# Second attention: a unit's second piece of mixed scores moves ahead of the second group of weight products on TensorE

**Profiler page.** One profiled execution on the slowest core, in us unless ns is written; L12 is line 12 of the kernel. 1 busy time (PEld: TensorE's weight loads), 2 busy tenths in 40 slices (PEclk: granted clock), 3 DMA queues, 4 the chain that ended last, 5 costly groups with the idle time before them and its releaser, 6 DMA issues. The chain is left out here.

```text
span 3032.9 us, 55107 instructions
## 1 busy us (share of the span) xinstructions
PE 2215.7 (73%) x15932; PEld 1169.4 (39%) x15932; DVE 2021.6 (67%) x7931; ACT 1687.0 (56%) x3681; POOL 896.9 (30%) x3431
## 2 busy tenths in 40 slices
PE   2699969766777776776576996795677677677765
PEld 1233331243444444444342333322344444444453
DVE  4367624379888987879325774243978888888881
ACT  2167722226777877877222775212367877777751
POOL 2000000005666654545020000000166665544430
PEclk7789968856788888887687998696567888888878
DMA  2300010122333333431222001111223334434302
GB/s 73 91 1 1 0 53 5 71 64 80 90 94 110 113 112 102 119 103 41 85 75 63 1 0 30 28 56 42 67 80 87 110 107 114 117 107 115 93 5 102
DMA packets 182202, 212.91 MB, mean 70 GB/s; under 512 B 75497, under 2 KB 155513, under 8 KB 181113
## 3 DMA queue, kind: packets, MB, share of 16 engines
q1 hardware_dynamic: 181912, 209.56, 24.6%
HBM read 112.40 MB, written 96.99 MB: 69 GB/s over the span
## 5 line engine op out<-in xcount | busy, mean ns | idle before, releaser
L1486 PE MATMUL pc<-mix,ex 128*128 128x128 f32 (+2 forms) x2560 | 509.1, 342 | 441.8 <-ACT aT L1597 225.3
L1486 PEld LDWEIGHTS pc<-mix,ex 128*128 128x128 f32 (+2 forms) x2560 | 376.9, 218 | 681.9 <-DVE mix L1762 249.6
L1466 PE MATMUL pb<-dots,kron_pre 128*128 128x116 f32 (+40 forms) x784 | 380.4, 606 | 57.3 <-DMA dots<-dots_dram 56.5
L614 ACT ACTIVATE pt<-st 128x512 f32<-128x512 f32 x512 | 296.7, 602 | 174.9 <-PE st L542 168.6
L636 DVE TENSOR_REDUCE mx<-sm 128x1 f32<-128x1024 f32 x256 | 306.9, 1219 | 121.8 <-PE sm L527 111.6
L1560 ACT ACTIVATE junk<-xs,bound 128x212 bf16<-128x212 f32 (+44 forms) x416 | 336.7, 809 | 26.3 <-POOL bound L1361 25.7
L1597 ACT COPY aT<-pc 68x128 f32<-68x128 f32 (+4 forms) x704 | 233.0, 337 | 148.0 <-PE pc L1486 145.7
L1722 DVE MAX8 seg<-wk 128x8 f32<-128x26 f32 (+61 forms) x1664 | 243.3, 222 | 0.0
L1572 ACT ACTIVATE below<-xs,bound 128x212 bf16<-128x212 f32 (+25 forms) x208 | 168.4, 810 | 123.0 <-POOL bound L1361 96.1
L1542 ACT COPY dstage<-pa 128x72 f32<-128x72 f32 (+24 forms) x200 | 144.5, 725 | 162.7 <-PE pa L1447 160.6
L1685 DVE TENSOR_SCALAR_CACHE_REDUCE wk<-xs,bound 128x212 f32<-128x212 f32 (+25 forms) x208 | 170.2, 856 | 94.6 <-POOL bound L1361 94.2
(11 more groups left out here) (284 smaller groups left out, 3635.2 us busy)
## 6 DMA issues: line engine op xcount, KB each, us to landing
qT_dram<-qT SPq DMA_DIRECT2D x2, 4096.0 KB
qg<-qT_dram SPq DMA_DIRECT2D x64, 128.0 KB, 6.0
at_dram<-ostage SPq DMA_DIRECT2D x32, 256.0 KB, 6.5
mixed_out<-at_dram SPq DMA_DIRECT2D x16, 512.0 KB, 10.0
qsp<-qk_parts SPq DMA_DIRECT2D x6, 768.0 KB
ksp<-qk_parts SPq DMA_DIRECT2D x6, 768.0 KB
dots_dram<-dstage SPq DMA_DIRECT2D x16, 249.0 KB
dots_dram<-dstage SPq DMA_DIRECT2D x16, 241.0 KB
```

The costliest lines, as they stand in the source:

```text
L614: nc.scalar.activation(pt[:, kt, :], st[:, kt % 2, :], ACT.Exp).then_inc(st_free, 1)
L1466: mm = nc.tensor.matmul(pb[:, n % 2, 0:c1 - c0], kron_pre[:].rearrange("p h i -> p (h i)"), dots[:, t % 3, c0:c1], start=True, stop=not end)
L1486: mm = nc.tensor.matmul(pc[0:rows, b, m * P:(m + 1) * P], ex[:, p % 2, j, first_of[kb]:first_of[kb] + rows], mix[:, j, :], start=True, sto ...
```

**Old kernel.**

| | before |
|---|---|
| time, median of 3 runs | 3021.35 us (3017.48 to 3045.21) |
| profiled execution: its time / its span | 3034.58 us / 3032.9 us |
| TensorE matmul busy | 2215.7 us, 73% |
| VectorE busy | 2021.6 us, 67% |
| ScalarE busy | 1687.0 us, 56% |
| GpSimd busy | 896.9 us, 30% |
| mean granted TensorE clock | 0.813 |

**Task.**

```python
dots = jnp.einsum('bhid,bhjd->bhij', q, k) * QK_SCALE
dots = jnp.einsum('hg,bgij->bhij', W_pre_th, dots)        # heads mixed: "blend"
dots = jnp.where(causal[None, None], mask_value, dots)
vk = jax.lax.top_k(dots, TOPK)[0][..., -1:]               # TOPK = 64
dots = jnp.where(dots < vk, mask_value, dots)
attn = jax.nn.softmax(dots, axis=-1)
attn = jnp.einsum('hg,bgij->bhij', W_post_th, attn)       # mixed again and turned: "back"
out = jnp.einsum('bhij,bhjd->bhid', attn, v)              # "weigh"
```

**Modification.** In each iteration's list on TensorE, the second pieces of pair i + 3 stand between group 0 and group 1 of the first unit's weight products, where they stood behind group 1. The third pieces stand ahead of group 0 of the second unit, where they stood behind it. No instruction is added or removed, and the lists of the other engines are as they were.

```diff
                         for i in range(-3, PR + 1):
                             tiles = tiles_at(i)
-                            back(i - 1, 0, 0, 2)
+                            back(i - 1, 0, 0, 1)
                             blend(i + 3, (2, 3))
+                            back(i - 1, 0, 1, 2)
                             for tile in tiles[:1]:
                                 scores(*tile)
                             back(i - 1, 0, 2, 4)
+                            blend(i + 3, (4, 5))
                             back(i - 1, 1, 0, 1)
-                            blend(i + 3, (4, 5))
                             for tile in tiles[1:2]:
                                 scores(*tile)
                             back(i - 1, 1, 1, 4)
```

**After the run.** Faster: a run takes 0.61% less time than it did.

| | before | after |
|---|---|---|
| time, median | 3026.27 us (16 runs, 3012.79 to 3047.77) | 3010.69 us (16 runs, 2995.02 to 3031.19) |
| ratio after / before | | 0.9939, 95% interval 0.9914 to 0.9963 |
| profiled execution: time / span | 3034.58 / 3032.9 us | 3004.85 / 3003.2 us |
| TensorE, VectorE, ScalarE, GpSimd busy | 2215.7, 2021.6, 1687.0, 896.9 us | 2210.2, 2018.2, 1690.0, 898.7 us |
| mean granted TensorE clock, profiled execution | 0.813 | 0.820 |

The kernel is faster by 0.6%: the ratio compares the means, which lie 18.6 us apart (11 to 26 by the interval); the medians lie 15.6 us apart. That is small, but clear of noise. Busy times stay nearly as they were, so the gain is in the waits.

A forecast was written before the change was run, and what follows sets the result against it. No single engine is full where the change acts; VectorE and ScalarE take turns. Of a 21 us ceiling most is absorbed, leaving 0.4 us for each of 16 iterations, 6 us: predicted 3015 us, range 2998 to 3028.

The forecast's parts named there:

- The piece comes 1.3 us earlier, 21 us for 16 iterations: After a TensorE value block, the second piece starts at about 1347.6 instead of 1348.9; 21 us is the ceiling.
- ScalarE gains only the gather wait, 0.32 us, because the score tile has the same work ahead of it: Behind a value block, ScalarE already waits 1.99 us for TensorE's score tile; only the 0.32 us gather wait is filled.
- Most of it is absorbed, so 0.4 us for each of 16 iterations: VectorE arrives earlier at a bound it already waits for, 2.02 us in one iteration; 6 us gained in all.
- No change in the other iterations: TensorE idles about 0.3 us for the piece's buffer, but ScalarE takes the first copy only at 1284.38: no loss expected.
- The other side: the group reaches ScalarE late, 33 us lost: Group behind two blends reaches ScalarE late in all 66 iterations, 0.5 us each: 3054 us; slower by over 1%: 0.04.

**Why the prediction was right, and where its sum was too small.**

The prediction said 3015 us in a range of 2998 to 3028 and "within 1%"; the median is 3010.69 us and the ratio 0.9939. The place and the direction were right, the gain was larger than forecast: 6 us said, 18.6 us measured (11 to 26). That the time came within 4 us of the forecast is partly luck: the forecast started from the median of three runs, 3021.35 us, and the median of sixteen is 3026.27. The 16 executions after also had a slightly higher granted clock of TensorE than 31 others of the kernel before, which goes with about 6 us; what the trace shows at the place of the change is 15.5 us, 13.4 with the lengths of the value blocks themselves set aside.

**The main cause of the outcome.** In the iteration after a block of value products VectorE stands still until the second piece of scores comes, and the piece stood behind a group of weight products (about 1.0 us), which itself waited 0.32 us for a copy of the block's result. With the piece ahead of that group VectorE takes it 1.48 us earlier after the block that was traced. With the new order in those 16 iterations alone, the two stretches in which second pieces exist (pair 28 to 63 of each batch) got 13.0 us shorter, of 15.5 us with the whole change; with the new order everywhere else, 3.2 us.

**The piece comes 1.3 us earlier, 21 us for 16 iterations.** Right in the main: 1.48 us was measured at one block, a little more than the 1.3, and 13.0 us came out for the 16, below the 21.

**ScalarE gains only the gather wait, 0.32 us, because the score tile has the same work ahead of it.** Nearly right: it stages the tile 0.48 us earlier. But ScalarE also waited for VectorE's mask, 13.7 us in the first batch's stretch, and that wait fell to 4.6 us. The prediction did not count this way from VectorE's lateness to ScalarE. What it is worth isn't shown: before the same instruction ScalarE's wait for the search bound rose from 25.8 to 46.4 us.

**Most of it is absorbed, so 0.4 us for each of 16 iterations.** This is the term that was too small. It rested on one row, a wait of 2.02 us for the search bound in one iteration of the wider pairs (53 to 54), and was applied to all. The waits that the prediction gave for the whole stretch (23.0 us for pieces, 23.2 for the bound) came from 1100 to 1410 us, which leaves out pairs 29 to 42. Among the wider pairs it is true: that same wait grew to 3.02 us, and from pair 44 to 60, with the change made only there, 5.5 us less waiting for pieces stood against 6.0 us more for the bound. For the narrower pairs it isn't: from pair 32 to 44 VectorE, the busiest engine there, waited 22.2 us for pieces and 0.3 us for the bound, so the gain met hardly any other wait at first. A new one grew all the same: with the whole change 15.0 us less for pieces stood there against 10.6 more for the bound, and the 12 iterations got 5.1 us shorter.

Runs on parts of the change give the sizes. With the new order only after the four narrower blocks of each batch, the three iterations of the first batch that follow the last three of these blocks waited 4.0 us less for pieces and 0.8 us more for the bound, and got 3.5 us shorter; from pair 28 to 44 the two batches got 8.2 us shorter once the length of the value blocks themselves is set aside, 1.0 us for each of the 8 iterations instead of 0.4. After the wider blocks alone it was 5.5 us, of which 2.5 lie in an iteration that got as much shorter in a run where it was not changed; the other 3.0 are 0.4 us each, as forecast. Halving ScalarE's exponentials points the same way: it took 21.9 us off the wider part of the two stretches and 1.2 us off the narrower, so there ScalarE hardly sets the pace. Each figure comes from one profiled execution, so the sizes are rough.

**No change in the other iterations.** Wrong as a statement, nearly right in the sum. Where pairs are just wide enough for two pieces, VectorE waited for both of them in plain iterations too (those that follow no value block), and the new order took such an iteration from 13.8 to 13.1 us. With the new order in plain iterations alone that gain was lost again at the next value block, where the iteration grew from 13.8 to 15.3 us. With the whole change it is even these that got shorter: from pair 32 to 44 the nine plain iterations took 4.1 us less in each batch, and the three behind a block 1.0 us less in the one and 0.4 more in the other. So the gain is one of the whole cycle of four iterations; the order after the block is what it needs, not where it has to show.

**The other side: the group reaches ScalarE late, 33 us lost.** It does reach it late: ScalarE's wait for weight products rose from 21.5 to 39.9 us in the first batch. No loss of that kind shows: with the new order in plain iterations alone the two stretches got 3.2 us shorter, not longer. ScalarE's next work is to stage the score tile, which has the same work ahead of it on TensorE in either order; that wait fell from 45.6 to 7.0 us. Some 18 us of the wait just moved one instruction up in ScalarE's list.

Not settled: what holds the bound back once pieces come early. With exponentials of half the length VectorE's wait for it was lower in both orders, but rose by as much from the old order to the new (36.5 us in the two stretches, 37.4 with full ones); TensorE's clock spoiled that comparison.

**What to carry to other kernels.**

A gain on one engine is absorbed first of all where that engine already waits for something else, and in a pipeline over growing sizes that changes along the way: look up the competing wait in each stretch (here 0.3 us in one and 23.2 us in another) before taking one row for all. Where there is none, one can still grow once the engine comes earlier (here to 10.9 us), so the saved wait is an upper bound. In an in-order list, put what a waiting engine needs ahead of what its consumer will pick up only after another wait. And judge a change of half a per cent by the stretch that it touches, with parts at another clock set aside, since the whole time may not resolve it; a stretch that nothing touched, read the same way, tells how much such a figure is worth.

**What the runs showed of the hardware.**

Most of the spread between executions of one kernel goes with TensorE's granted clock, and that spread is wider than what the change is worth. The block of value products ahead of pair 33, first batch: the windows view (us, then busy us and instructions of each engine, granted clock, DMA share, GB/s) gives for the kernel before

```profile
944.90:951.90 7.00, 7.00 (x162) 5.92 (x161) 4.46 (x17) 3.53 (x8) 2.57 (x8) 1.00 0.40 123
```

and for the run with the new order in the wide cycles only, where neither this block nor anything ahead of it had been changed

```profile
938.20:949.90 11.70, 11.70 (x162) 9.82 (x161) 4.09 (x15) 3.76 (x9) 2.68 (x10) 0.50 0.23 69
```

The same instructions took 7.0 us at the upper level, 2.4 GHz, and 11.7 us at the lower, 1.2 GHz. Shortly before the clock fell, TensorE had stood idle for 2.39 us waiting for ScalarE, as the group behind that wait shows:

```profile
934.59 1.33 PE L1486 MATMUL pc<-mix,ex 128*128 128x128 f32 x8 [2.39 <-ACT aT L1600]
```

The Trainium skill, "TensorE: Matmul & The Clock Gate", section "What's actually happening", has the clock follow how busy TensorE has recently been, at half or full rate. The trace agrees as to the two levels, 0.50 and 1.00. That a pause brings the lower one is not shown: in the same run a longer pause came before, and the clock stayed at 1.00 behind it (a line of the timeline, then one of the windows view):

```profile
927.86 1.11 PE L1486 MATMUL pc<-mix,ex 128*68 128x128 f32 x8 [3.35 <-DVE mix L1765]
928.00:933.00 5.00, 4.20 (x50) 2.25 (x49) 4.42 (x17) 3.57 (x9) 2.79 (x13) 1.00 0.27 84
```

Over the 31 executions of the kernel before that were taken with the experiments, the time falls by 20 us for each 0.01 that the mean granted clock is higher (correlation -0.93). The mean clock was 0.818 there and 0.821 in the 16 executions after. By that slope, an estimate, about 6 us of the difference between the two sets of runs goes with the clock, and 11 us are left at the same clock, beside the 15.5 us of the stretches in the one pair of profiles (13.4 with the value blocks set aside). The same slope puts the runs with the new order after value blocks alone 7 us below the kernel before, and those with it everywhere else 2 us above, each uncertain by about 4 us: the order in which the stretches have them. Whether the new order itself raises the clock or chance did, the runs don't tell.
